# A graph attention kernel: where GpSimd announces a gathered block

**Profiler page.** How to read it: one execution, slowest core, us unless ns; L and a number is a source line. 1 busy time by engine, 2 the same in 40 slices (tenths; PEclk the granted TensorE clock), 3 DMA queues, 4 the chain that set the end, 5 groups by cost and what they waited for, 6 DMA issues and landing times. The chain is left out here.

```text
span 6805.7 us, 113516 instructions
## 1 busy us (share of the span) xinstructions
PE 4648.8 (68%) x27409; PEld 3588.3 (53%) x27409; DVE 3624.0 (53%) x11001; ACT 2112.9 (31%) x6088; POOL 4826.0 (71%) x4797
## 2 busy tenths in 40 slices
PE   2699999999999985555555555556666666666655
PEld 2467677667777764444444444445454444455443
DVE  5688888888888887333333333334333333333324
ACT  3577777777777776000000000002000000000001
POOL 2777677777777755777777777773777777777775
PEclk7899999999999998555555555555555555555556
DMA  5777777777777756222222222222111111111115
GB/s 183 247 218 217 217 215 217 213 217 218 216 220 222 215 162 206 53 53 53 53 53 53 53 53 53 53 53 60 34 35 34 34 35 34 35 34 34 33 27 164
DMA packets 518284, 778.47 MB, mean 114 GB/s; under 512 B 144324, under 2 KB 394972, under 8 KB 517481
## 3 DMA queue, kind: packets, MB, share of 16 engines
q0 software_dynamic: 176288, 376.45, 21.5%
q1 hardware_dynamic: 303586, 359.85, 16.6%
q10 hardware_dynamic: 37783, 34.96, 1.6%
HBM read 693.70 MB, written 81.14 MB: 114 GB/s over the span
## 5 line engine op out<-in xcount | busy, mean ns | idle before, releaser
L1736 POOL DMA_INDIRECT c_g<-conv_table,c_idx x3128 | 2969.2, 949 | 1074.7 <-issue 953.0
L1815 PE MATMUL c_sums<-c_g,acc 128*128 x7040 | 1965.2, 439 | 1689.1 <-SPq L1699 1592.3
L1815 PEld LDWEIGHTS c_sums<-c_g,acc 128*128 128x128 f32 x7040 | 1621.2, 321 | 2185.8 <-issue 2175.0
L1037 POOL DMA_INDIRECT acc<-gat_table,ga_idx x1564 | 1598.2, 1022 | 612.7 <-issue 450.3
L1779 DVE TENSOR_TENSOR acc<-acc,c_sums 128x128 f32 (+1 forms) x1760 | 447.7, 254 | 2657.6 <-PE c_sums L1815 2435.8
L1427 PE MATMUL ga_sums<-ga_wg,ga_S 128*128 128x265 f32 x3520 | 917.4, 404 | 23.8 <-DVE ga_wg L1296 18.8
L1764 DVE TENSOR_SCALAR acc<-iota_row,c_dcol 128x128 f32<-128x128 f32 x3520 | 805.6, 322 | 1.5 <-issue 0.7
L1427 PEld LDWEIGHTS ga_sums<-ga_wg,ga_S 128*128 128x128 f32 x3520 | 642.7, 192 | 189.8 <-DVE ga_wg L1296 55.0
L1377 PE MATMUL ga_dstp<-ga_oht,ga_h 128*128 128x256 bf16 x5280 | 729.1, 275 | 8.5 <-DVE ga_prod L1229 8.3
L1229 DVE SCALAR_TENSOR_TENSOR ga_prod<-acc,ga_a_dst,ga_dstp 128x512 f32<-128x512 f32 x880 | 621.4, 735 | 114.1 <-ACT acc L1075 104.3
L1920 ACT COPY acc<-t_tp 128x512 f32<-128x512 f32 (+1 forms) x25 | 14.4, 576 | 1992.8 <-PE t_tp L1938 1992.8
(11 more groups left out here) (252 smaller groups left out, 3698.4 us busy)
## 6 DMA issues: line engine op xcount, KB each, us to landing
ga_h<-h_parts SPq DMA_DIRECT2D x880, 192.0 KB
ga_dl<-dl_rows SPq DMA_DIRECT2D x110, 512.0 KB
c_g<-conv_table,c_idx POOLq DMA_INDIRECT x3128, 2.5
acc<-gat_table,ga_idx POOLq DMA_INDIRECT x1564
h_parts<-h_split SPq DMA_DIRECT2D x14, 1344.0 KB, 5.2
gat_table<-h_out SPq DMA_DIRECT2D x14, 952.0 KB, 6.5
x_rows<-md_x SPq DMA_DIRECT2D x14, 896.0 KB, 7.0
fc_x<-x_rows ACTq DMA_DIRECT2D x98, 128.0 KB, 2.0
```

The lines of the kernel that those rows point to most:

```text
L1037: pool.indirect_dma_start(G[:, (v * PC + j) * HROW:(v * PC + j + 1) * HROW], None, gat_table, bass.IndirectOffsetOnAxis(idx[:, c:c + 1], 0 ...
L1736: pool.indirect_dma_start(G[:, c % (2 * SLOTS), :], None, table, bass.IndirectOffsetOnAxis(idx[:, c:c + 1], 0)).then_inc(rows_in[c // 2 % ...
L1815: last = nc.tensor.matmul(sums[:, b % R, 0:width], S[:, u * CH + 2 * b + j, :], flat[:, bass.ds(slots[b] * (2 * width) + j * width, width) ...
```

**Starting point.**

| | before |
|---|---|
| median of 3 runs | 6793.72 us (6788.56 to 6800.89) |
| the profiled execution: its own time | 6807.54 us |
| the profiled execution: span in the profile | 6805.7 us |
| attention's gathers, first and last start | 304.2 and 2509.6 us |
| busy over the whole span | PE 68%, DVE 53%, ACT 31%, POOL 71% |

**Task.**

```python
h = jnp.maximum(_layernorm(x), 0.0)
h = (h @ W.T).reshape(n, H, D)
h_src, h_dst = h[src], h[dst]
alpha = einsum('ehd,hd->eh', h_src, a_src) + einsum('ehd,hd->eh', h_dst, a_dst)
enc = relu(edge_attr @ edge_W.T + edge_b).reshape(-1, H, D)
alpha = alpha + sum(enc * h_dst, axis=-1)
alpha = where(alpha >= 0, alpha, 0.2 * alpha)
ex = exp(alpha - segment_max(alpha, dst)[dst])
attn = ex / maximum(segment_sum(ex, dst)[dst], 1e-10)
out = segment_sum(h_src * attn[..., None], dst)
...  # residual, then two graph convolutions and a dense layer
```

**Patch.** The announcement of a block moves from ahead of the fourth gather of the next block to the head of the `fill` after that, behind all four gathers of the next block and ahead of the wait for a free slot. Two blocks are filled ahead of the loop in place of one, the loop's indices shift by one, and the last block but one is announced after the loop.

```diff
                 def fill(k, r, free, pairs, first=False):
-                    v, n = k % NB, k // NB
+                    v = k % NB
+                    if not first:
+                        announce((k - 2) % NB, r * (ROUND // NB) + (k - 2) // NB)
                     if k % IG == 0:
                         pool.wait_ge(idx_in, 16 * (IR * r + k // IG + 1))
                     pool.wait_ge(wg_done, free)
                     take_waits(pool, held)
                     for j in range(2 * pairs):
-                        if j == 2 * pairs - 1 and not first:
-                            announce((k - 1) % NB, r * (ROUND // NB) + (k - 1) // NB)
                         c = k % ROUND * PC + j
                         pool.indirect_dma_start(...).then_inc(rows_in[v], 16)
...
                 fill(0, 0, USED, PB, True)
-                rounds = (BLOCKS - 1) // ROUND
+                fill(1, 0, USED, PB, True)
+                rounds = (BLOCKS - 2) // ROUND
                 with pool.Fori(0, rounds) as i:
-                    for k in range(1, ROUND + 1):
-                        if k % FREES == 1:
+                    for k in range(2, ROUND + 2):
+                        if k % FREES == 2:
                             regs = load_frees(nc, free_row[0:1, bass.ds(ROUND * i + k, FREES)])
-                        fill(k, i, regs[(k - 1) % FREES], PB)
+                        fill(k, i, regs[(k - 2) % FREES], PB)
...
+                announce((BLOCKS - 2) % NB, (BLOCKS - 2) // NB)
                 b = BLOCKS - 1
                 pool.wait_ge(rows_in[b % NB], 16 * PC * (b // NB) + 32 * (PAIRS - b * PB))
```

More of the change, by code:

```diff
@@ L1053, in _ @@
                 fill(0, 0, USED, PB, True)
-                rounds = (BLOCKS - 1) // ROUND
+                fill(1, 0, USED, PB, True)
+                rounds = (BLOCKS - 2) // ROUND
                 with pool.Fori(0, rounds) as i:
-                    for k in range(1, ROUND + 1):
-                        if k % FREES == 1:
+                    for k in range(2, ROUND + 2):
+                        if k % FREES == 2:
                             regs = load_frees(nc, free_row[0:1, bass.ds(ROUND * i + k, FREES)])
-                        fill(k, i, regs[(k - 1) % FREES], PB)
-                for k in range(1, BLOCKS - ROUND * rounds):
+                        fill(k, i, regs[(k - 2) % FREES], PB)
+                for k in range(2, BLOCKS - ROUND * rounds):
                     b = ROUND * rounds + k
-                    if k % FREES == 1:
+                    if k % FREES == 2:
                         regs = load_frees(nc, free_row[0:1, b:min(b + FREES, BLOCKS)])
-                    fill(k, rounds, regs[(k - 1) % FREES], min(PB, PAIRS - b * PB))
+                    fill(k, rounds, regs[(k - 2) % FREES], min(PB, PAIRS - b * PB))
+                announce((BLOCKS - 2) % NB, (BLOCKS - 2) // NB)
                 b = BLOCKS - 1
```

**Forecast.** The prediction took GpSimd to set the pace mostly in attention, with TensorE's 80.3 us wait behind ScalarE alone recoverable. Half of that, 40 us, gave 6793.7 - 40 = 6753 us, 8 times in 10 between 6714 and 6796.

**Effect.** Run time went down by 0.88%.

| | before | after |
|---|---|---|
| median of 6 runs each | 6791.14 us (6779.15 to 6800.89) | 6731.98 us (6728.27 to 6734.41) |
| ratio of the runs | | 0.9912, 95% interval 0.9899 to 0.9925 |
| the profiled execution: its own time | 6807.54 us | 6728.27 us |
| the profiled execution: span | 6805.7 us | 6726.4 us |
| first to last start of attention's gathers | 2,205.4 us | 2,132.4 us |

The kernel is 59.2 us faster by the medians.

What follows compares the result with a forecast made beforehand.

Steps and rivals of the forecast that it cites:

- GpSimd mostly runs at its own pace: Attention phase: a gather takes 949 ns, the next starts 0.30 us later, about 5.0 us for a block of four.
- 65 to 100 us: GpSimd's time in attention expected back from landing stalls: 100.2 less 119 x 0.30, plus what longer gathers hide.
- The 119: Places in attention where GpSimd stood for a block's landing, 100.2 us in all; most of these stalls should go.
- the 57.7 us for a slot: GpSimd's idle time in attention, read as waiting for a slot that VectorE had to free.
- The term that was too small: Attention: of TensorE's idle time only the 80.3 us behind ScalarE's copy can come back; 40 us taken.
- The half: Share taken of TensorE's 80.3 us wait behind ScalarE's copy in attention: 40 us off the kernel's time.
- a shift: Announcement up to 1.25 us later in attention: not a loss where GpSimd sets the pace.
- strongest way to the other side: TensorE sets attention's pace; 81 announcements each come 0.6 us later, giving 6842 us; slower by over 0.2% had 0.15.

**Why the prediction was right, and which term was too small.**

- **The main cause.** The kernel became 59.2 us faster, from 6791.14 to 6731.98 us, because GpSimd stopped standing idle for landings. Before, it waited for the landing of a block's last gather with only three further gathers between, and while it waited it issued nothing. Moving the wait behind the fourth gather took nearly all of that away: the idle time put down to a landing fell from 100.2 us in 119 places to 29.5 us in 82, of which 24.6 us (82 x 0.30) precede any gather anyway. With the wait alone put back ahead of the fourth gather, and the announcement left where the change has it, the kernel took 6816.37 us, 1.0019 times the kernel before (6805.88 us beside it), and the whole gain was gone. With both put back in the changed loop it took 6803.47 us, a ratio of 0.9997. So the gain is the stall's, and neither the loop's new shape nor the announcement's place has part in it.
- **GpSimd sets the pace.** The prediction said that GpSimd mostly runs at its own pace and that the others wait for it. That held: with the wait one gather earlier still, behind two, the announcements could have come sooner, yet the kernel took 6959.38 us, 1.0227 times before, and ScalarE waited 232.9 us for announcements in place of 116.7.
- **How much GpSimd would gain.** The prediction gave 65 to 100 us: the 100.2 us less 0.30 us for each of 119 gathers, plus what longer gathers hide. The stretch from first to last gather became 73.0 us shorter, which by the names in the profile splits so: idle time at landings beyond 0.30 us a gather 64.5 to 4.9, a gain of 59.6; the gathers' own busy time 1598.2 to 1569.2, a gain of 29.0; issue beyond 0.30 us 31.8 to 17.5, a gain of 14.3; waits for a free slot beyond 0.30 us 43.0 to 72.9, a loss of 29.9. By place the shift is larger: ahead of the fourth gather, where only a landing was waited for, 86 us beyond the usual gap in 97 gathers (17.2 us of it under VectorE's name), of which at most 12.1 us are left; at a block's first gather the waits that name VectorE rose from 25.7 to 72.9 us. So the prediction misread its rows in two ways. The 119 were too many for stalls: only 65 of them waited longer than usual, about 1.0 us each beyond it, and the rest bear the landing's name at 0.30 us. And of the 57.7 us for a slot a part was landings too. The 29.0 us of shorter gathers aren't shown to come from the stall, because with the stall back and the announcement late they were nearly as short (1573.5 us) in a kernel that was no faster.
- **The term that was too small.** The prediction let only TensorE's 80.3 us behind ScalarE come back, and took half of it, 40 us. In the trace that wait fell to 10.4 us, by 69.9 us or 87%; the time fell by 59.2 us by the medians (0.88%, interval 0.75% to 1.01%). The half had nothing behind it, and the wait isn't shown to be a bound: with wait and announcement both put back in the changed loop it was 58.0 us, 22.3 less than before, and the time was that of before. The time, 6731.98 us against 6753 forecast, lay in the range, which was wide enough for the missing 21 us.
- **The price of a later announcement.** The prediction called it a shift where GpSimd sets the pace, and gave its strongest way to the other side 0.6 us for each of 81 waits, 49 us. Alone, with the stall kept, it cost at most about 13 us (a ratio of 1.0019, which also holds one more wait and increment a block). There the stalls at a block's first gather that name VectorE were 52.0 us, against 25.7 before. In the changed kernel the price is outweighed: ScalarE's wait for announcements is 34.7 us in place of 116.7. So it isn't quite free, as the prediction had it, but small against the stall.
- **What limits now.** Part of what GpSimd gained it gives back at the ring, where the stalls at a block's first gather that name VectorE are now 72.9 us. As they were 52.0 us with the announcement moved and the landing's stall kept, part of the rise goes with the later announcement, and not with a faster GpSimd. GpSimd now waits for the other engines more than for its own transfers, and TensorE's weight loads wait 102.1 us for the transfers of the edge attributes in place of 79.5.

A rule of the Trainium skill bears on this, in "DMA: Bandwidth & Descriptors", section "Rules for kernel authors": issue a DMA early and wait on its semaphore late, so that the fixed cost overlaps. The runs agree: with the wait behind two gathers the kernel took 1.0227 times the time of before, behind three in the changed loop 0.9997, behind four 0.9912; here the work that hides the landing is the issue of the next gathers.

**What to carry to other kernels.**

Where the engine that issues gathers also waits for them to announce them, put the wait as far behind the next issues as the landing takes, and check from the timeline at which issue the engine still stands idle beyond its usual gap. A landing that is asked for too early costs the issuer's throughput, which everyone behind it pays; an announcement one issue later cost at most about 13 us of 6,806 here. Count as stalls only the rows whose idle time exceeds the ordinary gap, not all that bear the transfer's name, and look in the kernel for the wait that stands at that place before trusting a name. What an engine behind waits is a hint, not a measure of the gain: here it fell by 69.9 us with a gain of 59.2 us, and by 22.3 us in a run without any gain.

**What the runs showed of the hardware.**

How long a block's last gather takes to land can be read from where the wait stalls. By the usual step of 1.25 us, a wait behind two gathers comes about 2.5 us after the end of the block's last gather, behind three 3.8 us, behind four 5.0 us. At that gather GpSimd stood idle beyond its usual gap in 226, 97 and 65 of 391 blocks, and the trace puts 176, 65 and 6 of these down to the landing. So about half of the landings took longer than 2.5 us, a sixth to a quarter longer than 3.8, and hardly any longer than 5.0, in a phase whose DMA engines are busy 72 to 76% of the time by the stretches of 400 us before and after (68% with the wait behind two gathers).

The increments of `rows_in` that the trace of the kernel before recorded (94% of them) agree: a block's last one came 2.7 us in the median after the end of its last gather, later than 2.5 us in 226 blocks, than 3.8 in 93, than 5.0 in 7, and 5.7 us at the latest. GpSimd's next gather, where it stood idle, began 0.78 us after that increment and not the usual 0.30 us after the gather ahead of it, so a landing counted just as the gather ahead ends already costs about half a microsecond (0.78 less 0.30).

The Trainium skill, "DMA: Bandwidth & Descriptors", section "Anatomy of one DMA — SWDGE (gpsimd) path", gives a fixed cost of about 2.0 us plus the bytes over 436 GB/s; for 128 rows of 272 floats, 139 KB, an estimate from that page is 2.3 us. About half of the measured landings lie above it by 0.2 us or more, though they are counted only from the end of the gather's own 0.95 us: what has to be hidden here is the slowest of them, and not the typical one.
